# A first cross attention rebuilt around packed probabilities, with its setup moved into self attention's tail

**Profile.** The page is one execution under the profiler, slowest core; times in us unless marked ns, Lnnn a source line. Parts: engine busy times, 40 slices in busy tenths (PEclk is TensorE's granted clock), DMA queues, the critical chain, the costliest instruction groups (busy, mean ns, idle before and its releaser), DMA issues. The chain is left out here.

```text
span 2177.0 us, 52954 instructions
## 1 busy us (share of the span) xinstructions
PE 1971.8 (91%) x18311; PEld 1402.0 (64%) x18311; DVE 1444.8 (66%) x3032; ACT 1142.9 (52%) x2079; POOL 773.3 (36%) x737
## 2 busy tenths in 40 slices
PE   7999689999979999999997999989999999994764
PEld 6999556667644444444445774458888888883543
DVE  5777589999944445545546964447777777774575
ACT  5777468888843333333335643345566666652233
POOL 1111256666623333333333420014444444441120
PEclk9999779999989999999999989999999999995776
DMA  4522300000014112111110007752222222221002
GB/s 170 146 39 39 81 19 8 7 9 7 3 39 159 45 78 78 42 75 78 73 45 1 0 2 299 304 189 86 85 84 84 76 82 84 84 61 50 1 9 69
DMA packets 124598, 157.09 MB, mean 72 GB/s; under 512 B 6556, under 2 KB 112284, under 8 KB 114716
## 3 DMA queue, kind: packets, MB, share of 16 engines
q1 hardware_dynamic: 123804, 155.67, 22.0%
q10 hardware_dynamic: 720, 0.46, 0.1%
HBM read 107.06 MB, written 49.05 MB: 72 GB/s over the span
## 5 line engine op out<-in xcount | busy, mean ns | idle before, releaser
L1485 POOL TENSOR_TENSOR e_pn<-e_p,e_rc 128x1232 f32<-128x1232 f32 x64 | 219.6, 3431 | 178.5 <-DVE e_rc L1718 178.5
L849 POOL TENSOR_TENSOR c_gu<-c_tb,c_sg 128x512 f32<-128x512 f32 x128 | 162.1, 1266 | 330.7 <-PE c_ps_y L894 164.1
L983 ACT ACTIVATE c_sg<-c_ps_a 128x512 f32<-128x512 f32 x160 | 95.6, 597 | 238.3 <-PE c_ps_b L879 238.1
L1570 PE MATMUL e_ps<-e_vo,EW 128*128 128x128 f32 x1280 | 175.3, 277 | 2.9 <-ACT EW L1638 2.9
L670 ACT ACTIVATE b_pT<-b_ps_t 77x512 f32<-77x512 f32 x256 | 145.0, 591 | 59.5 <-PE b_ps_t L602 54.7
L1539 PE MATMUL e_ps<-cT,e_g 128*128 (+1 forms) x1024 | 166.8, 296 | 5.2 <-ACT EW L1625 5.2
L878 PE MATMUL c_ps_a<-c_h,w_c_w 128*128 128x512 f32 x320 | 166.7, 603 | 0.0
L1638 ACT ACTIVATE EW<-e_ps 128x512 f32<-128x512 f32 (+1 forms) x192 | 99.9, 523 | 123.6 <-PE e_ps L1559 123.6
L879 PE MATMUL c_ps_b<-c_h,w_c_w 128*128 128x512 f32 x320 | 164.3, 595 | 0.0
L894 PE MATMUL c_ps_y<-c_gu,w_c_w 128*128 128x512 f32 x320 | 163.3, 592 | 0.5 <-POOL c_gu L849 0.5
L1570 PEld LDWEIGHTS e_ps<-e_vo,EW 128*128 128x128 f32 x1280 | 160.3, 193 | 3.8 <-issue 3.8
(11 more groups left out here) (383 smaller groups left out, 4347.9 us busy)
## 6 DMA issues: line engine op xcount, KB each, us to landing
e_vo<-vo_dram SPq DMA_DIRECT2D x64, 640.0 KB, 4.5
vo_dram<-e_vb SPq DMA_DIRECT2D x38, 1024.0 KB, 3.9
c_cb<-cb_dram SPq DMA_DIRECT2D x32, 1024.0 KB, 5.5
XT<-xT_dram SPq DMA_DIRECT2D x1, 3584.0 KB, 12.2
a_xa<-x_dram SPq DMA_DIRECT2D x1, 3584.0 KB, 22.0
sums_dram<-a_xa SPq DMA_DIRECT2D x14, 256.0 KB, 3.7
X<-sums_dram SPq DMA_DIRECT2D x7, 512.0 KB
CTX<-ctx_dram SPq DMA_DIRECT2D x1, 2464.0 KB
```

The source lines that it names most:

```text
L849: nc.gpsimd.tensor_tensor(gu[:, i % GR, :], tb[:, i % 2, :], sg[:, q, :], ALU.mult).then_inc(gp_sb, 1)
L1485: nc.gpsimd.tensor_tensor(pn[:, s % 2, 0:SC, :], p[:, s % 2].rearrange("p h k -> p k h"), rc[:, s % 2].unsqueeze(1).to_broadcast([S, SC, H ...
L1570: last = nc.tensor.matmul(ps_y[:, 0:D], pT[:, s % 2, j, :], vo[:, s, j, :], start=j == 0, stop=j == PC - 1)
```

**Timings so far.**

| what | value |
|---|---|
| median of three runs | 2184.51 us |
| profiled execution, its own time | 2178.81 us |
| its span on the core | 2177.0 us |
| busy share, TensorE / VectorE / ScalarE / GpSimd | 91% / 66% / 52% / 36% |
| phase A | 0 to about 258 us |
| phase B | about 263 to 623 us |
| phase B, window 380 to 420 us: TensorE / VectorE / ScalarE / GpSimd busy | 37.97 / 37.14 / 32.54 / 28.03 us of 40 |
| granted TensorE clock, 220:240, 240:260, 260:300, 300:340 us | 1.00, 0.66, 0.57, 1.00 |

**Task.**

```python
def _L0_xattn_ref(values, keys, queries, mask, Wv, Wk, Wq, Wo, bo):
    v = einsum('nlhd,ed->nlhe', values.reshape(N, v_len, 16, 8), Wv)   # k with Wk, q with Wq alike
    energy = einsum('nqhd,nkhd->nhqk', q, k)                  # 64 x 16 x 128 x 77
    energy = where(mask == 0, -1e20, energy)
    attention = softmax(energy / sqrt(128), axis=3)
    out = einsum('nhql,nlhd->nqhd', attention, v).reshape(N, q_len, 128)
    return out @ Wo.T + bo
x = layernorm(x + _L0_attn_ref(x, ...))
x = layernorm(x + _L0_xattn_ref(ctx, ctx, x, mask, ...))
```

**Patch.** Phase B packs `p` to 1232 columns plus 48 of padding, so that ten transposes of 128 columns replace 16 of 77; the host lays out the values to match (`ctxb`, 13 blocks of 32 columns per batch, sent in each step) and 13 matmuls replace 16. For heads 12 to 15 ScalarE takes exp straight from PSUM with the maximum as bias and sums in the same instruction; VectorE subtracts for 12 heads only. GpSimd adds the two halves of each row of the 12 heads and VectorE sums the 39 columns left. The copy of the attended rows goes from ScalarE to VectorE, and output and residual lag one step more. The masked weight products, the mask in bf16, the identity in bf16 and the first keys are made or loaded in phase A's tail. The last four steps of phase A write their rows to `X` directly, without the trip through DRAM. The second transfer of input rows in phase A waits until the transposed rows have landed, and ten steps of input are loaded ahead instead of eight.

```diff
 def phase_a
-    plan = Steps(N, 2, 4, 6)
-    FIRST = 8
+    plan = Steps(N, 2, 4, 8)
+    FIRST = 10
             sp.dma_start(xT[:, FIRST:N, :], dram["xT"][:, FIRST:N, :]).then_inc(landed, 16)
+            sp.wait_ge(landed, 16)
             sp.dma_start(xa[:, FIRST:N, :], dram["x"][:, FIRST:N, :]).then_inc(xa_in, 16)
...
+            for n in range(N - 4, N):
+                sp.wait_ge(r_sb, n + 1)
+                for j in range(2):
+                    sp.dma_start(st.X[2 * n + j:2 * n + j + 1], xa[64 * j:64 * j + 64, n, :]).then_inc(direct, 16)
...
+            act.wait_ge(bw_ps, 1)
+            nc.scalar.activation(st.GT[:], ps_q[:, 0:D], ACT.Copy, scale=b_scale)
+            nc.scalar.activation(st.WVO[:], ps_q[:, D:2 * D], ACT.Copy)
...
+            nc.tensor.matmul(ps_q[:, 0:D], st.w["b_wk"][:], st.w["b_wq"][:], start=True, stop=True)
+            nc.tensor.matmul(ps_q[:, D:2 * D], st.w["b_wv"][:], st.w["b_woT"][:], start=True, stop=True).then_inc(bw_ps, 1)
...
+                if isinstance(n, int) and N - 2 <= n < N + 2:
+                    dve.wait_ge(second_in, 16 * len(second))
+                    four = slice(16 * (n - N + 2), 16 * (n - N + 2) + 16)
+                    nc.vector.tensor_scalar(st.MB[:, four, :], st.KM[:, four, :], 0.0, -1e20, ALU.is_equal, ALU.mult)
 def phase_b
-    plan = Steps(N, 4, 4, 8, unroll=4)
+    plan = Steps(N, 4, 5, 8, unroll=4)
+    PB, HK = 10, H * SC
+    TG = ((0, 4), (4, 8), (8, 10))
+    VH = 12
+    PIECES = attended()
@@ GpSimd
-            nc.gpsimd.memset(vpad[:], 0.0).then_inc(cst, 1)
-            nc.gpsimd.memset(pT[:], 0.0).then_inc(cst, 1)
+            nc.gpsimd.memset(p[:, :, HK:PB * 128], 0.0).then_inc(cst, 1)
+            def halves(n, s):
+                done(pool, p_sb, n)
+                done(pool, rs_sb, n - 2)
+                ph = p[:, s, 0:VH * SC].rearrange("p (h k) -> p h k", k=SC)
+                half = SC // 2
+                nc.gpsimd.tensor_tensor(hs[:, s % 2, :, 0:half], ph[:, :, 0:half], ph[:, :, half:2 * half], ALU.add)
+                nc.gpsimd.tensor_copy(hs[:, s % 2, :, half:half + 1], ph[:, :, 2 * half:SC]).then_inc(hs_sb, 1)
             def step(n, s):
                 if plan.has(n + 2):
                     keys(n + 2, (s + 2) % 4)
+                if plan.has(n - 1):
+                    halves(n - 1, (s - 1) % 4)
                 if plan.has(n - 2):
                     normalize(n - 2, (s - 2) % 4)
-                if plan.has(n - 3):
-                    values(n - 3, (s - 3) % 4)
@@ TensorE
+            def masks(n, s):
+                done(pe, sub_sb, n - 1)
+                for r in range(4):
+                    if r == 3:
+                        done(pe, e3_sb, n - 1)
+                    nc.tensor.matmul(ps_s[:, r, 0:4 * SC], identb[:], mb[:, n, :].unsqueeze(1).to_broadcast([S, 4, SC]),
+                                     start=True, stop=False)
...
+                for j in range(a, b):
+                    last = nc.tensor.transpose(ps_t[:, (3 * s + c) % 2, S * (j - a):S * (j - a) + S], p[:, s, 128 * j:128 * j + 128],
+                                               st.ident[:])
...
+                for i, (c, t, first, final) in enumerate(PIECES):
+                    last = nc.tensor.matmul(ps_o[32 * t:32 * t + 32, 0:S], vb[:, s, 32 * i:32 * i + 32], pT[:, s % 2, c, :],
+                                            start=first, stop=final)
@@ ScalarE
-                nc.scalar.activation(flat, flat, ACT.Exp, scale=scale).then_inc(p_sb, 1)
+                nc.scalar.activation(flat, flat, ACT.Exp).then_inc(p_sb, 1)
+            def exps_bank(n, s):
+                done(act, mx_sb, n)
+                done(act, rc_sb, n - 2)
+                done(act, t_ps, n - 4, 3)
+                for j in range(H - VH):
+                    h = VH + j
+                    last = nc.scalar.activation(p[:, s, SC * h:SC * h + SC], ps_s[:, 3, SC * j:SC * j + SC], ACT.Exp,
+                                                bias=mx[:, s % 2, h:h + 1], accum_out=rs[:, s % 2, h:h + 1])
+                last.then_inc(e3_sb, 1)
             def step(n, s):
-                if plan.has(n - 1):
-                    exps(n - 1, (s - 1) % 4)
+                if plan.has(n - 3):
+                    copy_p(n - 3, (s - 3) % 4, 0)
                 if plan.has(n + 2):
                     rows_in(n + 2, (s + 2) % 4)
                 if s % 2 == 1 and plan.has(n + 3):
                     copy_keys(n + 3, (s + 3) % 4)
                 if plan.has(n - 3):
-                    copy_p(n - 3, (s - 3) % 4, 0)
                     copy_p(n - 3, (s - 3) % 4, 1)
+                if plan.has(n):
+                    exps_bank(n, s)
+                    exps(n, s)
+                if plan.has(n - 3):
+                    copy_p(n - 3, (s - 3) % 4, 2)
                 if plan.has(n + 4):
                     entry(n + 4, s)
-                if plan.has(n - 4):
-                    outputs(n - 4, s)
-                if plan.has(n - 3):
-                    copy_p(n - 3, (s - 3) % 4, 2)
-                    copy_p(n - 3, (s - 3) % 4, 3)
@@ VectorE
-                nc.vector.tensor_reduce(rs[:, s % 2, :], p[:, s], AX.X, ALU.add).then_inc(rs_sb, 1)
+                nc.vector.tensor_reduce(rs[:, s % 2, 0:VH], hs[:, s % 2], AX.X, ALU.add).then_inc(rs_sb, 1)
...
-                nc.vector.tensor_reduce(mx[:, s % 2], sc, AX.X, ALU.max).then_inc(mx_sb, 1)
+                nc.vector.tensor_reduce(mx[:, s % 2], sc, AX.X, ALU.max, negate=True).then_inc(mx_sb, 1)
...
             def step(n, s):
                 if plan.has(n - 2):
                     sums(n - 2, (s - 2) % 4)
+                if plan.has(n - 5):
+                    residual(n - 5, s)
                 if plan.has(n):
                     centre(n, s)
                 if plan.has(n - 4):
-                    residual(n - 4, s)
+                    outputs(n - 4, s)
```

More of the change, by code:

```diff
@@ L204, in phase_a @@
             "back_in", "later_in", "vec", "var_sb", "std_sb", "m_sb", "m_ps", "mean_sb")
-        (xv_sb,) = f.sems("xv_sb")
+        (xv_sb, second_in, bw_ps, direct) = f.sems("xv_sb", "second_in", "bw_ps", "direct")
+        b_scale = 1.0 / float(np.sqrt(D))
         block = f.block()
@@ L226, in _ @@
             sp.dma_start(xT[:, FIRST:N, :], dram["xT"][:, FIRST:N, :]).then_inc(landed, 16)
+            sp.wait_ge(landed, 16)
             sp.dma_start(xa[:, FIRST:N, :], dram["x"][:, FIRST:N, :]).then_inc(xa_in, 16)
             sp.wait_ge(p_sb, FIRST + 2)
+            for dst, src in second:
+                sp.dma_start(dst, src).then_inc(second_in, 16)
             for dst, src in later:
                 sp.dma_start(dst, src).then_inc(later_in, 16)
-            parts = [slice(8 * i, 8 * i + 8) for i in range(N // 8 - 1)] + [slice(N - 8, N - 4), slice(N - 4, N)]
+            parts = [slice(8 * i, 8 * i + 8) for i in range(N // 8 - 1)] + [slice(N - 8, N - 4)]
             for i, part in enumerate(parts):
@@ L432, in step @@
                     spread(n - 4, s)
+                if isinstance(n, int) and N - 2 <= n < N + 2:
+                    dve.wait_ge(second_in, 16 * len(second))
+                    four = slice(16 * (n - N + 2), 16 * (n - N + 2) + 16)
+                    nc.vector.tensor_scalar(st.MB[:, four, :], st.KM[:, four, :], 0.0, -1e20, ALU.is_equal, ALU.mult)
+                if isinstance(n, int) and n == N + 1:
+                    nc.vector.tensor_copy(st.IDB[:], st.ident[:])
             plan.run(dve, step)
@@ L460, in _, with attended @@
                                            op0=ALU.mult, op1=ALU.mult)
+def attended():
+    last = lambda t: -(-308 * (t + 1) // 128)
+    chunks = [list(range(308 * t // 128, last(t))) for t in range(4)]
+    return [(c[i], t, i == 0, i == len(c) - 1) for i in range(max(map(len, chunks))) for t, c in enumerate(chunks) if i < len(c)]
 def phase_b(nc, st, dram):
     N = B
-    plan = Steps(N, 4, 4, 8, unroll=4)
+    plan = Steps(N, 4, 5, 8, unroll=4)
     PW = 2 * SC
-    MC = 8
-    scale = 1.0 / float(np.sqrt(D))
+    PB, HK = 10, H * SC
+    TG = ((0, 4), (4, 8), (8, 10))
+    VH = 12
+    PIECES = attended()
     with ExitStack() as ctx:
         f = Frame(nc, ctx, "b")
-        km = f.sb("km", [S, N, SC], I32)
-        mb = f.sb("mb", [S, N, SC], BF16)
+        mb, identb, gt, wvo = st.MB, st.IDB, st.GT, st.WVO
         xs = f.sb("xs", [S, 2, D])
         xT = f.sb("xT", [D, 4, S])
-        ct = f.sb("ct", [D, 2, PW])
+        ct = st.CT
         kp = f.sb("kp", [D, 2, PW])
@@ L480, in phase_b @@
         mx = f.sb("mx", [S, 2, H])
-        p = f.sb("p", [S, 4, H, SC])
+        p = f.sb("p", [S, 4, PB * 128])
         rs = f.sb("rs", [S, 2, H])
         rc = f.sb("rc", [S, 2, H])
-        vpad = f.sb("vpad", [128, 2, 544])
-        pT = f.sb("pT", [128, 2, 4, 4, S])
+        hs = f.sb("hs", [S, 2, VH, SC // 2 + 1])
+        vb = f.sb("vb", [128, 4, len(PIECES) * 32])
+        pT = f.sb("pT", [128, 2, PB, S])
         oT = f.sb("oT", [D, 2, S])
```

(120 more changed lines are left out.)

24 lines of the change are left out of this document (8 added, 16 removed).

**After the run.** New time over old: 0.9841, so faster.

The changed kernel took 2151.15 us (median of four, 2149.58 to 2151.51) against 2185.59 us before in the same session: a ratio of 0.9841, 95% interval 0.9824 to 0.9858, 34.4 us less. It was forecast at 2142 us, between 2124 and 2162.

The account below looks back on a forecast made before the run. It took VectorE and TensorE together to bound phase B, GpSimd afterwards; 37 us from the steps plus seam gains, less phase A's cost, made 42 us off 2184.5: 2142 us, with 2124 to 2162 holding it 8 times in 10.

Parts of the forecast that it names:

- the main term: Phase B's steady steps: pitch from 5.20 to about 4.6 us, 0.6 us off each of some 62 steps, 37 us.
- 1.1 us a step off TensorE: Phase B: six of 16 transposes and three of 16 matmuls go, about 1.1 us a step, leaving TensorE 3.9.
- VectorE's busy time, forecast to fall from 4.8 to 3.9 us: Phase B, per step: subtraction loses 0.36 us, the sum about 0.87, and a copy of 0.28 is added.
- GpSimd becomes the limit and the pitch should be about 4.6 us: Phase B: GpSimd's instructions, with the halves added, sum to 4.6 us a step and set the pitch.
- The strongest way to the other side: Phase B: ScalarE's in-order waits close a ring (maximum, exps, mask, scores) at 5.3 us; no gain, 2190 us; slower given 0.03.
- the clearing, the mask and the weight products: Seam between phases: the 3.6 us clearing, the mask's transfers and weight products leave the path, some 5 to 7 us.
- the rows' last trip through DRAM: Seam between phases: dropping this trip may give 1 to 2 us more.
- 1 lost at phase A's start: Start of phase A: the larger first loads may cost 1 us.

**Why the prediction was right, and which step of it was not.**

The prediction said 42 us less, in the range 2124 to 2162 us; the kernel took 34.4 us less, 2151.15 us. The direction and most of the way were right, the main term was taken too large; the range was wide enough to hold any gain from 22 to 60 us.

**The main cause of the gain is VectorE's shorter step in phase B.** Before, VectorE bound the loop with 5.09 us of instructions in a step of 5.24 (1.42 sum, 1.39 maximum, 1.44 subtraction and three short ones), one behind the other, with no wait for another engine in the trace (start us, duration us):

```profile
401.41 1.39 DVE L718 TENSOR_REDUCE b_mx<-b_ps_s 128x16 f32<-128x1232 f32 x1
402.95 1.44 DVE L721 TENSOR_TENSOR b_p<-b_ps_s,b_mx 128x1232 f32<-128x1232 f32 x1
404.31 0.28 DVE L728 TENSOR_TENSOR X<-b_ps_o,X 128x128 f32 x1
404.73 0.29 DVE L730 BATCH_NORM_STATS2 STATS<-X  x1
404.94 1.42 DVE L710 TENSOR_REDUCE b_rs<-b_p 128x16 f32<-128x1232 f32 x1
406.48 0.25 DVE L713 RECIPROCAL b_rc<-b_rs 128x16 f32<-128x16 f32 x1
406.65 1.39 DVE L718 TENSOR_REDUCE b_mx<-b_ps_s 128x16 f32<-128x1232 f32 x1
```

The change leaves it 4.30 us: the subtraction over 12 heads costs 1.12 us and the sum over the halves 0.63, with a copy of 0.28 added. The step fell to 4.82 us, 26.1 us over 63 steps. With VectorE's sum over all 16 heads put back alone, and everything else as changed, the 63 steps took 323.7 us in place of 303.8: 19.9 of the 26.1 us were gone, and the kernel took 2171.3 us (2182.1 before the change in that session).

**TensorE's relief was needed too, but less.** With as many transposes per step as before (six of the ten made twice) the 63 steps took 8.6 us more, where the sum put back cost 19.9. Together that is more than the 26.1 us gained, so the two are not shares of one sum. The forecast took 1.1 us a step off TensorE; its busy time fell by 0.5 (4.97 to 4.43 us). Six transposes are worth 0.66 us in the rows, and the 13 matmuls with the values take as long as the 16 did (1.07 and 1.08 us). VectorE's busy time, forecast to fall from 4.8 to 3.9 us, fell to 4.1.

**The step that failed was "GpSimd becomes the limit and the pitch should be about 4.6 us".** The sum of GpSimd's instructions was right: 2.25 + 1.00 + 0.70 + 0.46 + 0.21 = 4.62 us a step, 91% busy (219.6 of 240 us). The pitch was 4.82, so the term of 37 us (0.6 us a step) came out as 26.1 (0.42). What holds the step is not one full engine but work that passes between engines in their fixed orders. In every second step ScalarE, whose copies wait for TensorE's transposes and those for GpSimd's division, copies the keys as well, comes to the four exps 0.7 us after the maximum is ready, and keeps the fourth bank's mask and GpSimd's next input waiting (0.45 and 0.70 us). Such steps last 5.00 us, the others 4.64. Taking 1.03 us a step off GpSimd (it divided only 8 of 16 heads) shortened the 63 steps by 8.9 us; taking the accumulator reads off ScalarE's four exps, 0.36 us a step on an engine busy 84% of the time, shortened them by 9.7. Either one makes all steps 4.67 to 4.68 us, which fits a chain that runs through both.

The Trainium skill, in Perfetto Trace Analysis, section Identifying the Most-Contended Engine, says to take the engine with the highest occupancy and optimize it first, for GpSimd by its busy share. By that rule GpSimd comes before ScalarE here (91% against 84%). The runs do not bear that order out: 0.36 us a step off the less busy ScalarE gave 9.7 us over the 63 steps, 1.03 us off GpSimd 8.9, and the two kernels took 2141.2 and 2140.1 us, the same within their intervals. The same page, in Optimization Strategy, goes on to look for the gaps on that engine and what releases them; by that rule, the trace agrees, since GpSimd's gaps end on ScalarE's `b_xs` (15.4 us in 22 waits, 340 to 560 us).

**The strongest way to the other side was half real.** It said that a ring, a chain of waits from the maximum over exps, mask and scores back to the next maximum, would close at 5.3 us, from ScalarE's waiting in order. Waiting of this kind is there; it makes one step 5.00 us and does not bind in the next. The forecast gave the four exps no time of their own; from the first start to the last accumulator read they take 1.35 us (403.32 to 404.67), and 0.99 without the read of 0.24 us behind each.

**What holds the relieved step at about 4.67 us is more than one ring.** That the ring of maximum, subtraction, mask, output and scores alone does it did not hold: with the maximum 0.32 us shorter, on top of the lighter division, the step went only from 4.68 to 4.60. The timeline of that kernel suggests a second ring, through the transposes' copies and the exps on ScalarE, of 4.7 us in the steps with keys; that it binds was not tested.

**The seam between the phases gave less than forecast.** Forecast were 5 to 7 us for the clearing, the mask and the weight products, 1 to 2 for the rows' last trip through DRAM, and 1 lost at phase A's start. From phase A's end to phase B's first instruction, where the rows' trip lay, 3.3 us went (5.6 to 2.3), and from there to the first maximum 4.4 (11.7 to 7.3); no run put the parts back one by one. But phase A ended 3.2 us later, so the first maximum came 4.5 us earlier in all. With phase A's old start put back it ended 1.4 us earlier, with 2.5 us of spread among executions of the new start, so the cause of the later end stays open. At phase B's end another 1.7 us went, which was not forecast, and no run shows why. The stretch behind phase B, which was not changed, was 3.1 us longer in the one pair of traces; in seven traces of the changed kernel and its variants it took 1551.6 to 1556.9 us, so the difference lies within what it varies by itself.

**One part of the change buys nothing.** With the halves taken off GpSimd and twelve heads summed by VectorE directly, the 63 steps took 303.8 us, as with them, and the kernel 2149.8 us.

**What to carry to other kernels.**

When a change takes work off the engine that bounds a loop, the fullest engine's busy time after it is a lower bound for the new step, not its length (GpSimd was busy 4.4 us of a step of 4.82). Write down the rings that a single buffer closes, with each engine's order of work in them, and the extra work of every second step; here such a step was 0.36 us longer than the one beside it, 0.18 on average. To find what binds a loop whose engines are all near 90%, put one instruction's worth of time back on each engine in turn: here 0.8 us a step on VectorE cost 19.9 us over 63 steps, 0.66 us on TensorE 8.6.

**What the runs showed of the hardware.**

- A row sum that an exp on ScalarE gives along is an instruction of its own in the trace: 0.235 us behind an exp of 77 columns that takes 0.352. Overlapped, an exp with its read occupies 0.30 us and one without 0.25 (46.5 us for 188 of them). Four of them with reads, 1.35 us for 308 columns, take longer than one exp over 924 columns from SBUF, 1.01 us.
- GpSimd's elementwise operations on float32: 1232 columns 2.25 us, 616 columns 1.22, 456 columns 1.00, 308 columns 0.70. The first, second and last fit 1.67 ns a column and 0.19 us besides; the one over 456 columns is 0.05 us above that.
- The maximum over 1232 columns lasted 1.38 to 1.44 us depending on the kernel (1.39 before; with the sign turned 1.44 in the changed one, 1.42 in the two variants with longer sums on VectorE), over the same shape; why is open.
- The same unchanged stretch behind phase B, nearly three quarters of the program, took 1551.6 us in one trace and 1555.2 to 1556.9 in six others, and phase A's end moved by 2.5 us among six traces with the same phase A. A difference of that size in one pair of traces need not come from an edit.
